# Weight stage of a transformer layer in another order: down weights ahead of the output weight

### What does this kernel compute?

```python
def ternarize_weights(w):
    gamma = jnp.mean(jnp.abs(w))
    return jnp.sign(jnp.round(w / (gamma + EPS))) * gamma
def bitlinear(x, w):
    xn = layer_norm(x)
    x_hat = xn + jax.lax.stop_gradient(absmax_quant(xn) - xn)
    w_hat = w + jax.lax.stop_gradient(ternarize_weights(w) - w)
    return jnp.einsum('bsd,od->bso', x_hat, w_hat)
...
xn = _layernorm(x, axis=-1)
# _L0_attn_ref: W_qkv (1536 x 512), 16 heads, softmax, W_o (512 x 512)
# _L0_ffn_ref: bitlinear(gelu(bitlinear(xn, w_fc)), w_proj), w_fc 2048 x 512, w_proj 512 x 2048
x = x + _L0_attn_ref(xn, L0_attn_W_qkv, L0_attn_W_o) + _L0_ffn_ref(xn, L0_ffn_w_fc, L0_ffn_w_proj)
```

### What does the change do?

The loads of the down weight go ahead of the output weight's. On VectorE the largest absolute output weight comes behind the first piece of down masks instead of ahead of the fc threshold, and the low halves of the output weight come behind all down masks. On TensorE the parts of the fc sum are added ahead of the transposes of x, those of the down sum ahead of fc tile 11, and the output weight is transposed ahead of down tile 8. ScalarE sums two pieces of the down weight ahead of the first fc copies, the other two behind four copies each, and scales the output weight behind eight down tiles. `difference`, `column_sum` and `add_parts` move in the text and stay as they are.

```diff
--- before.py
+++ after.py
@@ -127,6 +127,7 @@
 
         u32 = [(c, j) for j in range(THIRDS) for c in range(CD)]
         N32 = len(u32)
+        SUMS_AT = 11
         piece = lambda k: slice(4 * k, 4 * k + 4)
         cols4 = lambda k: slice(k * BANK, (k + 1) * BANK)
 
@@ -139,11 +140,11 @@
             rows = w_fc.rearrange("(j p) d -> p j d", p=P)
             for k in range(4):
                 sp.dma_start(wfc[:, piece(k)], rows[:, piece(k)]).then_inc(ld_fc[k], 16)
-            sp.wait_ge(full32, N32)
-            sp.dma_start(wo, W_o.rearrange("(j p) d -> p j d", p=P)).then_inc(ld_o, 16)
             rows = w_proj.rearrange("(j p) f -> p j f", p=P)
             for k in range(4):
                 sp.dma_start(wproj[:, k], rows[:, k]).then_inc(ld_proj[k], 16)
+            sp.wait_ge(full32, N32)
+            sp.dma_start(wo, W_o.rearrange("(j p) d -> p j d", p=P)).then_inc(ld_o, 16)
 
         @block.gpsimd
         def _(pool):
@@ -256,8 +257,6 @@
                                                ALU.subtract, ALU.mult)
             last.then_inc(x2_ready, 1)
 
-            dve.wait_ge(ld_o, 16)
-            nc.vector.tensor_reduce(sums[:, 1:2], wo, axis=AX.XY, op=ALU.max, apply_absolute_value=True).then_inc(summed, 1)
             thresholds(0, S["gamma1"])
             fc_piece(0)
             fc_piece(1)
@@ -266,19 +265,22 @@
                 nc.vector.tensor_tensor(xl[:, 0, c, :], ps[:, c, :], xh[:, 0, c, :], ALU.subtract).then_inc(xl_ready, 1)
             fc_piece(2)
             fc_piece(3)
+            thresholds(1, S["gamma2"])
+            proj_piece(0)
+            dve.wait_ge(ld_o, 16)
+            nc.vector.tensor_reduce(sums[:, 1:2], wo, axis=AX.XY, op=ALU.max, apply_absolute_value=True).then_inc(summed, 1)
+            proj_piece(1)
             dve.wait_ge(reduced, 2)
             link(nc.vector.tensor_scalar(wo_scale[:, 1:2], total[:, 1:2], 1e-30, 1.0 / TOP, ALU.max, ALU.mult))
             nc.vector.reciprocal(wo_scale[:, 0:1], wo_scale[:, 1:2]).then_inc(wo_scaled, 1)
             nc.vector.tensor_tensor(S["oscale"], S["vscale"], wo_scale[:, 1:2], ALU.mult)
-            thresholds(1, S["gamma2"])
-            proj_piece(0)
+            proj_piece(2)
+            proj_piece(3)
             dve.wait_ge(wo_scaled, 1)
             for c in range(CD):
                 dve.wait_ge(wo_hi, c + 1)
                 nc.vector.scalar_tensor_tensor(keep["wol"][:, c, :], ps[:, c, :], wo_scale[:, 0:1], keep["woh"][:, c, :],
                                                ALU.mult, ALU.subtract).then_inc(wo_out, 1)
-            for k in (1, 2, 3):
-                proj_piece(k)
             link(nc.vector.reciprocal(S["inv1"], S["gamma1"]))
             link(nc.vector.tensor_scalar(S["ninv1"], S["inv1"], -1.0, None, ALU.mult))
             nc.vector.tensor_tensor(S["gamma12"], S["gamma1"], S["gamma2"], ALU.mult)
@@ -297,6 +299,35 @@
                                                wqkv[:, 4 * j + r, c * P:(c + 1) * P], id32[:])
                 last.then_inc(full32, 1)
 
+            def difference(u, plus, minus):
+
+                wait(pe, out16, u - 2)
+                for r in range(4):
+                    nc.tensor.matmul(pst[:, u % 3, r * P:(r + 1) * P], plus[r], id16[:], start=True, stop=False)
+                    last = nc.tensor.matmul(pst[:, u % 3, r * P:(r + 1) * P], minus[r], nid16[:], start=False, stop=True)
+                last.then_inc(full16, 1)
+
+            def column_sum(f):
+                pe.wait_ge(out16, CF + f + 1)
+                last = nc.tensor.matmul(psw[:], ones16[:], keep["t2T"][:, f, :], start=(f == 0), stop=(f == CF - 1))
+                if f == CF - 1:
+                    last.then_inc(cs_full, 1)
+
+            def output_weight():
+                pe.wait_ge(ld_o, 16)
+                for c in range(CD):
+                    pe.wait_ge(xl_ready, c + 1)
+                    for r in range(4):
+                        last = nc.tensor.transpose(ps[:, c, r * P:(r + 1) * P], wo[:, r, c * P:(c + 1) * P], id32[:])
+                    last.then_inc(wo_full, 1)
+
+            def add_parts(k):
+
+                pe.wait_ge(parts, 4 * k + 4)
+                nc.tensor.matmul(psw[:, 4 * k:4 * k + 4], ones[:], part[:, 4 + 8 * k:8 + 8 * k], start=True,
+                                 stop=True).then_inc(added, 1)
+
+            add_parts(0)
             pe.wait_ge(x2_ready, 1)
             for c in range(CD):
                 pe.wait_ge(free32, N32)
@@ -304,43 +335,18 @@
                     last = nc.tensor.transpose(ps[:, c, i * P:(i + 1) * P], x2[:, i, c * P:(c + 1) * P], id32[:])
                 last.then_inc(t_full, 1)
 
-            def difference(u, plus, minus):
-
-                wait(pe, out16, u - 2)
-                for r in range(4):
-                    nc.tensor.matmul(pst[:, u % 3, r * P:(r + 1) * P], plus[r], id16[:], start=True, stop=False)
-                    last = nc.tensor.matmul(pst[:, u % 3, r * P:(r + 1) * P], minus[r], nid16[:], start=False, stop=True)
-                last.then_inc(full16, 1)
-
-            def column_sum(f):
-                pe.wait_ge(out16, CF + f + 1)
-                last = nc.tensor.matmul(psw[:], ones16[:], keep["t2T"][:, f, :], start=(f == 0), stop=(f == CF - 1))
-                if f == CF - 1:
-                    last.then_inc(cs_full, 1)
-
-            def add_parts(k):
-
-                pe.wait_ge(parts, 4 * k + 4)
-                nc.tensor.matmul(psw[:, 4 * k:4 * k + 4], ones[:], part[:, 4 + 8 * k:8 + 8 * k], start=True,
-                                 stop=True).then_inc(added, 1)
-
-            add_parts(0)
             for u in range(CF):
+                if u == SUMS_AT:
+                    add_parts(1)
                 j, c = divmod(u, CD)
                 if c == 0:
                     pe.wait_ge(tern, j + 1)
                 cols = slice(c * P, (c + 1) * P)
                 difference(u, [above[:, 4 * j + r, cols] for r in range(4)], [fc_below[:, 4 * j + r, cols] for r in range(4)])
 
-            pe.wait_ge(ld_o, 16)
-            for c in range(CD):
-                pe.wait_ge(xl_ready, c + 1)
-                for r in range(4):
-                    last = nc.tensor.transpose(ps[:, c, r * P:(r + 1) * P], wo[:, r, c * P:(c + 1) * P], id32[:])
-                last.then_inc(wo_full, 1)
-
-            add_parts(1)
             for f in range(CF):
+                if f == 8:
+                    output_weight()
                 k, q = divmod(f, 4)
                 if q == 0:
                     pe.wait_ge(tern, 4 + k + 1)
@@ -383,24 +389,28 @@
                 act.wait_ge(t_full, c + 1)
                 nc.scalar.copy(xh[:, 0, c, :], ps[:, c, :]).then_inc(xh_ready, 1)
             proj_sum(0)
+            proj_sum(1)
             for u in range(4):
                 fc_out(u)
-            proj_sum(1)
+            proj_sum(2)
             for u in range(4, 8):
                 fc_out(u)
-            proj_sum(2)
-            for u in range(8, 12):
+            proj_sum(3)
+            for u in range(8, CF):
                 fc_out(u)
-            proj_sum(3)
-            for u in range(12, CF):
-                fc_out(u)
+
+            def proj_out(f):
+                act.wait_ge(full16, CF + f + 1)
+                nc.scalar.copy(keep["t2T"][:, f, :], pst[:, (CF + f) % 3, :]).then_inc(out16, 1)
+
+            for f in range(8):
+                proj_out(f)
             act.wait_ge(wo_scaled, 1)
             for c in range(CD):
                 act.wait_ge(wo_full, c + 1)
                 nc.scalar.activation(keep["woh"][:, c, :], ps[:, c, :], ACT.Copy, scale=wo_scale[:, 0:1]).then_inc(wo_hi, 1)
-            for f in range(CF):
-                act.wait_ge(full16, CF + f + 1)
-                nc.scalar.copy(keep["t2T"][:, f, :], pst[:, (CF + f) % 3, :]).then_inc(out16, 1)
+            for f in range(8, CF):
+                proj_out(f)
```

More of the change, by code:

```diff
@@ L298, in _ @@
                 last.then_inc(full32, 1)
-            pe.wait_ge(x2_ready, 1)
-            for c in range(CD):
[L302 to L305, removed]
             def difference(u, plus, minus):
@@ L327, in _ @@
             add_parts(0)
+            pe.wait_ge(x2_ready, 1)
+            for c in range(CD):
+                pe.wait_ge(free32, N32)
+                for i in range(4):
+                    last = nc.tensor.transpose(ps[:, c, i * P:(i + 1) * P], x2[:, i, c * P:(c + 1) * P], id32[:])
+                last.then_inc(t_full, 1)
             for u in range(CF):
+                if u == SUMS_AT:
+                    add_parts(1)
                 j, c = divmod(u, CD)
```

### Where does the old version spend its time?

One profiled execution on the slowest core, in us unless ns is written; L12 is line 12 of the kernel. 1 busy time (PEld: TensorE's weight loads), 2 busy tenths in 40 slices (PEclk: granted clock), 3 DMA queues, 4 the chain that ended last, 5 costly groups with the idle time before them and its releaser, 6 DMA issues.

```text
span 3286.9 us, 73574 instructions
## 1 busy us (share of the span) xinstructions
PE 3222.6 (98%) x30468; PEld 1530.8 (47%) x30468; DVE 2425.5 (74%) x3472; ACT 1996.4 (61%) x2969; POOL 1828.7 (56%) x659
## 2 busy tenths in 40 slices
PE   5999999999999999998999999999999999999999
PEld 4444444444444444442444444444444444444344
DVE  6777666666666776767888888888888888888544
ACT  5444444444444444440788888888888888888811
POOL 0333322323233333220789889888988988988900
PEclk8999999999999999997999999999999999999999
DMA  4132222222222223224343443433443343342296
GB/s 179 77 84 103 73 95 76 92 85 83 89 79 88 72 103 84 84 76 86 69 82 71 87 77 71 90 77 76 85 80 84 71 87 77 72 89 64 75 343 232
DMA packets 376191, 309.36 MB, mean 94 GB/s; under 512 B 300800, under 2 KB 317184, under 8 KB 365568
## 3 DMA queue, kind: packets, MB, share of 16 engines
q1 hardware_dynamic: 375872, 304.69, 34.6%
HBM read 96.99 MB, written 139.46 MB: 72 GB/s over the span
## 4 chain that ended last, share of the span: by engine, by line
PE 51%; DVE 1%; ACT 1%; DMA 0%; issue 0%; SPq 0%; DVEq 0%
PE es_for_maxima_and_scores L1205 27%; PE outputs L1226 13%; PE misc L1260 6%; PE es_for_maxima_and_scores L1301 5%; DVE half_maxima L1136 1%; ACT probs L1084 1%; PE misc L1243 0%; DMA k_stackT<-attention_scratch 0%; DMA q_stackT<-stack_scratch 0%; DVE q_stackT L1164 0%; ACT k_stackT L1095 0%; DMA q_stackT<-maxima_rows 0%; SPq L933 0%; DVE probs L1170 0%; ACT out_raw L1100 0%
## 5 line engine op out<-in xcount | busy, mean ns | idle before, releaser
L1136 DVE TENSOR_REDUCE half_maxima<-es_for_maxima_and_scores 128x1 f32<-128x512 f32 x2048 | 1274.8, 681 | 245.0 <-PE es_for_maxima_and_scores L1205 227.6
L1084 ACT ACTIVATE probs<-es_for_maxima_and_scores,scalars 128x512 f32<-128x512 f32 x2048 | 1245.9, 692 | 300.5 <-PE es_for_maxima_and_scores L1205 296.9
L1052 POOL TENSOR_TENSOR probs_sum<-probs_sum,probs 128x2048 f32<-128x2048 f32 x224 | 1027.0, 4585 | 23.8 <-ACT probs L1084 0.9
L1205 PE MATMUL es_for_maxima_and_scores<-k_stackT,q_stackT 96*32 96x512 f16 x8192 | 841.6, 389 | 11.8 <-DMA q_stackT<-stack_scratch 11.0
L1205 PE MATMUL es_for_maxima_and_scores<-q_stackT,k_stackT 98*32 98x512 f16 x8192 | 828.0, 382 | 8.3 <-ACT probs L1084 6.5
L1226 PE MATMUL outputs<-probs,v_rows 128*32 128x512 f32 x4096 | 536.1, 594 | 0.8 <-ACT probs L1084 0.8
L525 POOL TENSOR_TENSOR gelu_sum<-gelu_sum,gelu_out 128x1024 f32<-128x1024 f32 x96 | 254.5, 2651 | 451.8 <-ACT gelu_out L696 451.8
L1205 PEld LDWEIGHTS es_for_maxima_and_scores<-q_stackT,k_stackT 98*32 98x32 f16 x8192 | 321.9, 137 | 342.4 <-ACT probs L1084 108.6
L1052 POOL TENSOR_TENSOR probs_sum<-probs 128x2048 f32<-128x2048 f32 x64 | 292.9, 4577 | 213.7 <-ACT probs L1084 213.7
L1205 PEld LDWEIGHTS es_for_maxima_and_scores<-k_stackT,q_stackT 96*32 96x32 f16 x8192 | 237.0, 96 | 329.5 <-DVE half_maxima L1136 166.1
L758 PE MATMUL psA<-tile_xh,ternary_fcT 128*128 128x512 f16 x1024 | 388.2, 379 | 1.4 <-PEq L87 1.1
(11 more groups left out here) (162 smaller groups left out, 3328.0 us busy)
## 6 DMA issues: line engine op xcount, KB each, us to landing
stack_scratch<-hi_hi_lo_hi_rows SPq DMA_DIRECT2D x32, 1536.0 KB, 5.1
stack_scratch<-hi_hi_lo_hi_rows SPq DMA_DIRECT2D x32, 576.0 KB, 6.0
v_scratch<-v_rows_out SPq DMA_DIRECT2D x32, 576.0 KB, 6.9
tile_xs<-in_L_attn_x SPq DMA_DIRECT2D x16, 1024.0 KB, 4.8
x_plus_ffn_scratch<-tile_xs SPq DMA_DIRECT2D x16, 1024.0 KB, 3.9
v_rows<-v_scratch SPq DMA_DIRECT2D x32, 512.0 KB, 4.3
inverse_denominators<-denominators_scratch SPq DMA_DIRECT2D x256, 64.0 KB, 2.1
attention_scratch<-out_normed SPq DMA_DIRECT2D x64, 256.0 KB, 2.0
```

The lines of the kernel that those rows point to most:

```text
L1052: nc.gpsimd.tensor_tensor(acc[:, hf], pr[:, 0] if j == 1 else acc[:, hf], pr[:, j], ALU.add).then_inc(added, 1)
L1084: nc.scalar.activation(pr[:, w % 8, h, :], psS[:, bank(g, HG * w + h), :], ACT.Exp, scale=keep["scal"]["escale"]).then_inc(exp_done, 1)
L1136: nc.vector.tensor_reduce(mx[:, slot(n, 2), h, t, kh:kh + 1], psX[:, bank(n, r), :], axis=AX.X, op=ALU.max).then_inc(max_done, 1)
L1205: last = nc.tensor.matmul(out[q:q + 32, :], stationary[:, q:q + 32], moving, start=start, stop=stop)
```

### What were the times without the change?

| | before |
|---|---|
| time, median of 3 runs | 3287.73 us (3284.68 to 3289.45) |
| profiled execution, its own time | 3288.71 us |
| span in the profile | 3286.9 us |
| TensorE busy | 3222.6 us (98%) |
| VectorE busy | 2425.5 us (74%) |
| ScalarE busy | 1996.4 us (61%) |
| granted clock, mean | 0.986 |

### What was expected?

The second threshold bounds the weight stage: 7.2 us sooner, less transposes (1.9 us, perhaps twice) and other take-backs, puts the column sums' copy near 68 instead of 74.15. 6.2 us off 3287.7 gives 3281.5 us, range 3278.5 to 3285.

### Faster or slower?

Run time stayed within half a per cent, down by 0.18%.

| | before | after |
|---|---|---|
| median | 3285.59 us (3284.34 to 3290.45) | 3280.55 us (3275.82 to 3284.66) |
| ratio, 95% interval | | 0.9982 (0.9975 to 0.9989) |
| profiled execution, its own time | 3288.71 us | 3282.86 us |

What follows compares the result with a forecast made beforehand.

Steps and rivals of the forecast that it cites:

- The second threshold counts, and ScalarE's list sets its time: Weight stage: ScalarE's four sums and eight copies end near 47.6 us, so VectorE's second threshold can start near 47.9.
- The place of TensorE's addition, and the output weight's low parts exchanged for its maximum about evenly: Adding the down parts late left VectorE idle 6.56 us; between down tests, low parts leave and maximum enters, about even.
- The fc tests some 4 us sooner do not survive by themselves: VectorE's fc tests start some 4 us sooner, but ScalarE then has the longer list, so this gain alone is lost.
- The maximum moved back: VectorE's 2.28 us reduction of the output weight leaves its place ahead of the fc tests, starting them some 4 us sooner.
- ScalarE's re-placed copies: ScalarE's eight fc copies of 0.53 us, with four sums of about 1.9 us, end near 47.6 us; no separate gain given.
- Size of the threshold term: VectorE's second threshold starts near 47.9 us instead of 55.14, 7.2 us sooner.
- The transposes in the dense end, 1.9 us or twice that: TensorE's 16 output-weight transposes now stand between down tiles 7 and 8, costing 1.9 us, perhaps twice that at lower clock.
- The strongest way to the other side, the low clock reaching into the dense end and the next stage: Thinner TensorE work brings the low clock, eating the 6 us and more: 3290 us; chance of slower 0.06.

### Why was the prediction right, and where its terms were off?

The prediction said 3281.5 us, 6.2 us saved; measured were 3280.55 and 5.0 us. That the time fits better than the saving is luck: the kernel before took 3285.59 us in twenty executions, 2.1 less than in the three that the prediction started from. The main cause of the gain is the one it named: VectorE's second threshold, the one of the down weight, on which all tests of that weight (the compares that make its masks) wait, starts at 49.02 instead of 55.14 us, 6.1 us sooner, and the stage ends 4.7 us sooner (copy of the column sums at 69.46 instead of 74.15).

Where the threshold's gain comes from is counted from the layer norm of the first tokens, x normed, behind which the fc tests stand in VectorE's list and which came 0.55 us later in the changed kernel's trace: 6.67 us in all. With TensorE's addition of the down sum's parts moved alone it was 2.54; with everything of the change but ScalarE's new list, 2.69 more; with that list, the last 1.44. Each is from one traced execution.

- *The second threshold counts, and ScalarE's list sets its time.* Right for the new order. With the sums cut to a quarter of their columns, VectorE's wait of 4.27 us ahead of the threshold vanished, the threshold came 3.92 us sooner and all of that reached the stage's end; the time fell to 0.9970 of the kernel before.
- *The place of TensorE's addition, and the output weight's low parts exchanged for its maximum about evenly.* The exchange is even to 0.4 us: between the tests of the first and second piece the low parts took 2.63 us and the maximum takes 2.20. Moved alone in the old order, the addition brought the threshold 1.82 us forward and left the time where it was (ratio 0.9999, 0.9990 to 1.0008): in that trace VectorE then waited 1.56 us for the output weight's high parts between these tests. So the change's removal of the low parts from that place may be part of the gain; no run tried it by itself, and in that trace the low clock alone can account for the wait.
- *The fc tests some 4 us sooner do not survive by themselves.* Right with ScalarE's new list, and not with the old one. Counted from x normed they started 4.1 us sooner (at 32.70 instead of 36.22), 2.2 of it by the maximum, to which the prediction gave the whole, the rest by adding the fc sum's parts ahead of the transposes of x. With the maximum and the load of the output weight put back in front, the tests started at 34.37 and the second threshold still came no later (48.01). But with ScalarE's old list the earlier tests made the 2.69 us above: 1.8 of it is ScalarE's wait for fc tiles, which is gone, 0.9 that its first copies no longer go at the pace of TensorE's low clock. The new list takes away the same wait from the other side, for it has its first fc copy 7.6 us behind the first fc test (32.70 to 40.28) where the kernel before needed 3.2 (36.22 to 39.42). By an estimate from these numbers the new list with the tests at their old place would lose little; that was not run.
- *The maximum moved back.* It is better placed in front: there it fills a wait, while in the changed kernel its 2.28 us stand between two down tests on the path. By the trace the version with it in front ends the stage 4.85 us sooner, 2.2 of it by this; the medians of whole executions do not separate the two.
- *ScalarE's re-placed copies.* Worth 1.44 us of the threshold beside the changed kernel's trace, counted from x normed, and 1.95 beside a trace of the same list without a slow stretch ahead of the threshold. The prediction had no separate number for them.
- *Size of the threshold term.* 49.02 instead of the 47.9 of the prediction. Half of the difference is the loads and the norm of x, which came 0.55 us later in this execution than in the one before; over the eight traces x is normed from 29.56 to 30.55 us. The other half is TensorE's clock: its fc tiles from 41 to 47 us ran at 1.2 GHz (0.51 granted from 40 to 46), and ScalarE's two groups of four copies took 2.18 us each instead of 1.90. In the run with the output weight's transposes done twice, which has the same lists up to there and the clock at 1.00 from 36 us on, the threshold came 18.40 us behind x normed; the prediction's 47.9 is 18.3.
- *The transposes in the dense end, 1.9 us or twice that.* The step was right and 1.75 us by the trace: TensorE's run from down tile 4 to the last column sums grew from 9.09 to 11.28 us. The other 0.4 us are a slow stretch 0.3 us longer than before and a wait for ScalarE of 0.1. Where the transposes did fall on the low clock, with the addition moved alone, they took 3.18 us.
- *The strongest way to the other side, the low clock reaching into the dense end and the next stage.* The first half happened, the second not: tiles 4 to 7 ran partly at 1.2 GHz, 4.31 us instead of the 2.66 measured at the high clock, and from 60.6 to 400 us the clock was granted in full. But the kernel before has such a stretch at the same tiles (4.0 us), so only 0.3 us of the difference between the two comes from it.

What stays open: how often the changed kernel has that slow stretch. Each kernel was traced in one execution, and a wait of 2.19 us ahead of tile 4 was followed by the low clock in the changed kernel and not in the one with the short sums.

### What carries over to other kernels?

A chain of work over several engines is moved by the sum that comes last in it: follow the wait of the engine that idles (here 6.6 us of VectorE) back through every list that its release passes, and look at once for the next wait behind it, where the gain can end. Where two edits take away the same wait (here ScalarE's for the fc tiles, by earlier tests and by later copies), their gains do not add up, and each is to be tried without the other. Work that waits for nothing, such as a maximum over loaded data, by these traces belongs into an engine's wait and not between two steps of the path. Where a change is worth one or two thousandths of the time, the stage's own marks in the trace tell more than the medians, provided the same slow stretches of the clock are taken out.

### What did the runs show of the hardware?

TensorE's clock fell at other places in each trace. Down tiles that start 1.28 us apart at 1.2 GHz (column sums at 57.55 and 58.83 in the changed kernel) start 0.66 apart at 2.4. In the changed kernel a first slow stretch lay near 41 to 47 us and a second near 57 to 60.5. With the addition moved alone the slow stretch lay near 52 to 59 us, with ScalarE's old list near 48 to 55, and in four other traces there was none behind 46 us. The Trainium skill, in "TensorE: Matmul & The Clock Gate", section "What's actually happening", says that one kernel shows a varying number of slow matmuls from run to run, by the phase at its start; that would fit, but the stretches here lie inside the stage, and no kernel was profiled twice.

GpSimd's reduction over the partitions began 3.7 us after its input was there in the kernel before (33.67 to 37.35 us, while loads still ran: DMA share 0.90 from 33 to 37.4 us), 3.4 and 3.1 us in the two other traces with the maximum in front (37.75 and 36.78), and within 0.3 us in the changed one (54.67), where it took 2.21 us instead of 1.39. None of these was on the path; the cause was not tried.
